# FFN weight panels quantised without GpSimd, and the first chunk, channel mix and seam reordered, in a decoder layer

**Profiler page.** The page is one execution under the profiler, slowest core; times in us unless marked ns, Lnnn a source line. Parts: engine busy times, 40 slices in busy tenths (PEclk is TensorE's granted clock), DMA queues, the critical chain, the costliest instruction groups (busy, mean ns, idle before and its releaser), DMA issues.

```text
span 457.4 us, 5623 instructions; the slowest of 8 cores (447.8 to 457.4 us)
## 1 busy us (share of the span) xinstructions
PE 390.9 (85%) x1958; PEld 309.5 (68%) x1958; DVE 346.0 (76%) x618; ACT 261.2 (57%) x515; POOL 129.5 (28%) x154
## 2 busy tenths in 40 slices
PE   0489896999969876999799999969996779999996
PEld 0367675889959755988588878837775768754542
DVE  4699897988999997994848444677769895658663
ACT  1859967777764417742744255425249786547551
POOL 3062025040113446061000000044239583432110
PEclk9979998989988896989899999987889899999999
DMA  8772070606028300363166967632674434400001
GB/s 183 229 226 77 1 231 17 183 2 183 2 57 244 114 0 1 94 205 92 31 177 194 299 236 214 189 87 55 186 195 98 112 96 126 146 1 0 26 23 46
DMA packets 26731, 53.52 MB, mean 117 GB/s; under 512 B 1232, under 2 KB 1616, under 8 KB 26704
## 3 DMA queue, kind: packets, MB, share of 16 engines
q1 hardware_dynamic: 26704, 53.18, 41.4%
HBM read 52.12 MB, written 1.05 MB: 116 GB/s over the span
## 4 chain that ended last, share of the span: by engine, by line
PE 32%; DVE 26%; ACT 15%; DMA 11%; issue 10%; POOL 4%; SPq 1%; POOLq 0%; DVEq 0%; ACTq 0%
PE ps L1785 5%; DMA raw<-in_w_down 4%; PE ps L1988 3%; PE ps L1834 3%; DMA raw<-in_w_key 2%; PE ps L1674 2%; PE ps L1859 2%; DVE tm_x_lo L1142 2%; PE ps L1675 2%; ACT tm_mx L778 2%; PE ps L1679 2%; DVE tm_ab L1227 2%; PE ps L1790 2%; DMA raw<-in_w_gate 2%; ACT tm_hT L771 2%
## 5 line engine op out<-in xcount | busy, mean ns | idle before, releaser
L1674 PE MATMUL ps<-tm_x_hi,w_hi 128*128 128x512 f32 (+2 forms) x192 | 67.0, 364 | 11.3 <-ACT tm_x_hi L798 6.9
L1675 PE MATMUL ps<-tm_x_hi,w_lo 128*128 128x512 f32 (+2 forms) x192 | 65.6, 357 | 0.0
L1125 DVE TENSOR_TENSOR w_lo<-raw,w_hi 128x2048 fp32r<-128x2048 f32 x17 | 40.0, 2355 | 27.5 <-ACT w_hi L742 27.5
L1674 PEld LDWEIGHTS ps<-tm_x_hi,w_hi 128*128 128x128 f32 x192 | 39.1, 204 | 18.7 <-issue 6.5
L1679 PE MATMUL ps<-tm_x_lo,w_hi 128*128 128x512 f32 (+2 forms) x192 | 44.8, 356 | 4.1 <-DVE tm_x_lo L1142 4.1
L742 ACT ACTIVATE w_hi<-raw 128x2048 fp32r<-128x2048 f32 x17 | 32.5, 1920 | 24.3 <-DMA raw<-in_w_value 15.1
L1675 PEld LDWEIGHTS ps<-tm_x_hi,w_lo 128*128 128x128 f32 x192 | 39.3, 204 | 4.2
L1679 PEld LDWEIGHTS ps<-tm_x_lo,w_hi 128*128 128x128 f32 x192 | 33.4, 200 | 9.7 <-DVE tm_x_lo L1142 4.8
L1785 PE MATMUL ps<-cm_x_hi,w_hi 128*128 128x512 f32 (+1 forms) x80 | 30.0, 385 | 6.2 <-DVE cm_rl L1361 4.1
L823 ACT ACTIVATE raw<-raw 128x2048 f32<-128x2048 f32 x12 | 23.0, 1919 | 18.4 <-DMA raw<-in_w_down 11.0
L666 POOL TENSOR_TENSOR ln_sc<-ln_mv,eps 128x1 f32<-128x1 f32 (+1 forms) x6 | 2.1, 350 | 100.4 <-DVE ln_mv L1435 100.4
(11 more groups left out here) (251 smaller groups left out, 1056.6 us busy)
## 6 DMA issues: line engine op xcount, KB each, us to landing
raw<-in_w_gate SPq DMA_DIRECT2D x8, 1024.0 KB, 6.9
raw<-in_w_up SPq DMA_DIRECT2D x8, 1024.0 KB, 6.7
raw<-in_w_down SPq DMA_DIRECT2D x8, 1024.0 KB, 6.9
raw<-in_w_key SPq DMA_DIRECT2D x5, 1024.0 KB, 9.3
raw<-in_w_value SPq DMA_DIRECT2D x5, 1024.0 KB, 7.5
tm_xi<-in_x SPq DMA_DIRECT2D x2, 1024.0 KB, 13.5
raw<-in_w_recept SPq DMA_DIRECT2D x2, 1024.0 KB, 8.7
raw<-in_w_q SPq DMA_DIRECT2D x2, 1024.0 KB, 6.2
```

The lines of the kernel that those rows point to most:

```text
L1125: v.tensor_tensor(w_lo[n % RING][:, :, :], raw[i % RAW][:, :, :], w_hi[n % RING][:, :, :].bitcast(F32), ALU.subtract).then_inc(lo_done, 1)
L1674: mm(out[:, 0:N[c]], w_hi[i][:, k, cols], xh[k], start=k == 0, stop=False)
L1675: mm(out[:, 0:N[c]], w_lo[i][:, k, cols], xh[k], start=False, stop=False)
```

**Starting point.**

| what | value |
|---|---|
| time, median of 2 runs | 458.59 us (458.01 to 459.17) |
| the profiled execution | 459.18 us, its span 457.4 us on the slowest core (core 3) |
| spans of the 8 cores | 447.8 to 457.4 us |
| busy: TensorE, VectorE, ScalarE, GpSimd | 390.9 (85%), 346.0 (76%), 261.2 (57%), 129.5 us (28%) |
| VectorE multiply and add of a raw panel, L1456 | x8, 1270/1496/2396 ns min/median/max |
| VectorE clamp of a raw panel, L1465 | x12, 1215/1227/1796 ns |
| GpSimd subtraction into bfloat16, L682 | x12, 1892 to 1899 ns |
| ScalarE raise of a w_down panel, L1020 | x4, 2087/2101/2102 ns |
| granted TensorE clock, 296 to 331 us | 0.81 |
| issue of the first four loads of the second FFN pass | 295.65 to 328.2 us |

**Computes.**

```python
x = x + attn(_layernorm(x))        # RWKV time mix, then channel mix
#   k, v, r = xk @ W_key, xv @ W_value, sigmoid(xr @ W_recept); wkv scan; x + r * wkv @ W_out
#   channel mix: h = rmsnorm(x); x + sigmoid(xr @ W_recept2) * (square(relu(xk @ W_key2)) @ W_value2)
x = x + xattn(_layernorm(x), ctx)  # 16 heads of 64, 128 keys, Wq, Wk, Wv, Wo, bo
x = x + ffn(_layernorm(x))         # bitlinear:

def _weight_quant(w):
    scale = 1.0 / jnp.clip(jnp.mean(jnp.abs(w)), 1e-05)
    wq = jnp.clip(jnp.round(w * scale), -1.0, 1.0) / scale
    return w + jax.lax.stop_gradient(wq - w)

def _bitlinear(x, w):
    return jnp.einsum('bsi,oi->bso', _act_quant(x), _weight_quant(w))
gate = jax.nn.silu(_bitlinear(x, w_gate))
up = _bitlinear(x, w_up)
return _bitlinear(gate * up, w_down)
```

**Modification.**

- FFN panels: ScalarE raises 8 of the 12 (4 of w_gate after queries 1, 3, 5 and 6, and the 4 of w_down), VectorE the 4 of w_up. VectorE then subtracts the magic number and clamps above in one instruction from float32 into the bfloat16 panel, and clamps below in a second instruction on the bfloat16 panel. The raw buffer is free after the first of the two. GpSimd has no part in it.
- First chunk: VectorE normalises all four tiles, ScalarE interleaves the high parts of the key operand with the transposed copies, TensorE goes over the first two key blocks by k, and three decay scans (`tm_fade`) stand among the first statistics.
- Channel mix: `x_own` lies in memory of its own and is loaded earlier; the addition of it on GpSimd stands later; the low parts of the context keys (`kv_low(0)`) come after one more block of keys.
- Seam to cross attention: the low part of weight O0 comes after the residual additions and statistics, the means of the FFN weights are formed between the second and third tile, and the layer norm runs in groups of 2, 1, 1 tiles (3, 1 before).

```diff
-    x_own, _ = fixed("x_own", [P, TT, D], F32, at)
...
+    x_own, x_own_end = fixed("x_own", [P, TT, D], F32, spare)
...
-    LN_GROUPS = [(0, 3), (3, 4)]
+    LN_GROUPS = [(0, 2), (2, 3), (3, 4)]
...
-                        sp.wait_ge(quant_done, n0 + 1)
+                        sp.wait_ge(clamp_done, n0 + 1)
...
-            sp.wait_ge(cm_T_done, 2 * KT)
             r0 = PRE * CH + HALO
             sp.dma_start(x_own[:, :, :], x[r0:r0 + OWN, :].rearrange("(t p) f -> p t f", p=P)).then_inc(own_in, 16)
 
-            sp.dma_start(bo[:, :], t["bias"]).then_inc(bo_in, 16)
             last = raw_at[("w", VAL3)]
             for i in range(early + 1, last + 1):
                 load_raw(i)
+            sp.wait_ge(cm_T_done, 2 * KT)
+            sp.dma_start(bo[:, :], t["bias"]).then_inc(bo_in, 16)
...
-            pool.wait_ge(own_in, 16)
-            for tt in range(TT):
-
-                pool.wait_ge(cm_hp_done, tt + 2)
-                g.tensor_tensor(xt[:, 1 + tt, :], xt[:, 1 + tt, :], x_own[:, tt, :], ALU.add).then_inc(base_done, 1)
             pool.wait_ge(cm_xlo_done, 4 * KT)
             for b in (vb_hi, vb_lo):
                 g.memset(b[:, :, :, :].bitcast(F32), 0.0).then_inc(kv_zeroed, 1)
+            pool.wait_ge(own_in, 16)
+            pool.wait_ge(klo_done, 3 * KT)
+            for tt in range(TT):
+
+                pool.wait_ge(cm_hp_done, tt + 2)
+                g.tensor_tensor(xt[:, 1 + tt, :], xt[:, 1 + tt, :], x_own[:, tt, :], ALU.add).then_inc(base_done, 1)
...
-            def quantised(i):
-
-                j = raw_at[("f", i)]
-
-                if i < 2 * NI:
-                    pool.wait_ge(*panel_used[FF_AFTER[i // NI]])
-                else:
-                    pool.wait_ge(pv_done, PAIRS - 2)
-                pool.wait_ge(clamp_done, i + 1)
-                g.tensor_scalar(ff_dest(i), raw[j % RAW][:, :, :], 1.0, -MAGIC, ALU.mult,
-                                ALU.add).then_inc(quant_done, 1)
-
             layernorm_scales(0, LN_GROUPS, xa_stats, Chain(pool, xa_scales))
-            quantised(0)
...
-                    if c == 0 and i % 2:
-
-                        continue
...
                                  scale=vec[:, LNW, k:k + 1]).then_inc(hT_done, 1)
                     tm_part(c, k)
+                    if c == 0 and k:
+                        tm_high(c, 0, k - 1)
...
-            tm_normalise(0)
             weight_high(K)
             tm_transposed(0)
-            tm_highs(0, 0)
+            tm_high(0, 0, KT - 1)
...
-            act.wait_ge(base_done, TT)
+            act.wait_ge(cm_T_done, 2 * KT)
...
             for i in range(PAIRS):
                 q_high(i)
+                if i in FFQ_QUERIES:
+                    raise_panel(FFQ_QUERIES.index(i))
...
                     stat.mark(v.bn_stats(st[:, i, :], xi[:, c % 2, i, :]))
+                    if c == 0 and i == 0:
+                        for m in range(3):
+                            tm_fade(m)
...
-            for i in range(1, KT, 2):
+            for i in range(KT):
                 v.tensor_scalar(xi[:, 0, i, :], xi[:, 0, i, :], sc[:, 2, i:i + 1], sc[:, 3, i:i + 1], ALU.mult,
                                 ALU.add).then_inc(hp_done, 1)
...
-            tm_fade(1)
             tm_chunk_decay(0)
             tm_statistics(2)
             tm_recurrence(0, 0)
-            tm_fade(2)
...
-            kv_low(0)
             for m in range(KT, IT):
                 cm_relu(m + KT)
-                if m == KT:
+                if m == KT + 1:
+                    kv_low(0)
...
-            for n in range(3):
-                dve.wait_ge(mag_done, NI * (n + 1))
-                v.tensor_reduce(sums[:, n, 4:5], sums[:, n, 0:4], AX_X, ALU.add).then_inc(sums_done, 1)
-
-            mlink = Chain(dve, mean_link)
-            weight_low(Q1)
-
-            dve.wait_ge(total_done, 3)
-            mlink.mark(v.tensor_scalar(mean[:, :, 0], pMean[:, 0:3], 1.0 / (D * INNER), FLOOR, ALU.mult, ALU.max))
-            mlink.settle()
-            mlink.mark(v.tensor_scalar(mean[:, :, 2], mean[:, :, 0], 1.0 / 127.0, None, ALU.mult))
-            v.reciprocal(mean[:, :, 1], mean[:, :, 0]).then_inc(mean_done, 1)
-            weight_low(O0)
...
+            for n in range(3):
+                dve.wait_ge(mag_done, NI * (n + 1))
+                v.tensor_reduce(sums[:, n, 4:5], sums[:, n, 0:4], AX_X, ALU.add).then_inc(sums_done, 1)
+            weight_low(Q1)
+            mlink = Chain(dve, mean_link)
             for tt in range(TT):
+                if tt == 2:
+                    dve.wait_ge(total_done, 3)
+                    mlink.mark(v.tensor_scalar(mean[:, :, 0], pMean[:, 0:3], 1.0 / (D * INNER), FLOOR, ALU.mult,
+                                               ALU.max))
+                    mlink.settle()
+                    mlink.mark(v.tensor_scalar(mean[:, :, 2], mean[:, :, 0], 1.0 / 127.0, None, ALU.mult))
+                    v.reciprocal(mean[:, :, 1], mean[:, :, 0]).then_inc(mean_done, 1)
                 dve.wait_ge(val_done, tt + 1)
                 dve.wait_ge(gate_done, tt + 1)
                 v.tensor_tensor(cm_acc[tt], gate[:, tt, :], cm_acc[tt], ALU.mult).then_inc(gv_done, 1)
...
             def quantise_clamp(i):
-                w = raw[raw_at[("f", i)] % RAW][:, :, :]
+                w, q = raw[raw_at[("f", i)] % RAW][:, :, :], ff_dest(i)
+                if i in ACT_RAISED:
+                    dve.wait_ge(act_up, ACT_RAISED.index(i) + 1)
+                else:
+                    dve.wait_ge(up_done, DVE_RAISED.index(i) + 1)
+
                 if i < 2 * NI:
-                    dve.wait_ge(up_done, i + 1)
+                    dve.wait_ge(*panel_used[FF_AFTER[i // NI]])
                 else:
-
-                    dve.wait_ge(late_up, i - 2 * NI + 1)
-                v.tensor_scalar(w, w, MAGIC - 1.0, MAGIC + 1.0, ALU.max, ALU.min).then_inc(clamp_done, 1)
-
-            quantise_up(0)
-            quantise_clamp(0)
+                    dve.wait_ge(pv_done, PAIRS - 2)
+                v.tensor_scalar(q, w, -MAGIC, 1.0, ALU.add, ALU.min).then_inc(clamp_done, 1)
+                dve.wait_ge(clamp_done, i + 1)
+                v.tensor_scalar(q, q, -1.0, None, ALU.max).then_inc(quant_done, 1)
+
+            weight_low(O0)
...
                 if i in FFQ_QUERIES:
-                    quantise_up(FFQ_QUERIES.index(i) + 1)
-                    quantise_clamp(FFQ_QUERIES.index(i) + 1)
+                    quantise_clamp(FFQ_QUERIES.index(i))
...
+            def tm_first_keys():
+
+                pe.wait_ge(lo_done, K + 1)
+                xh, xl = ([x_part(b, 0, 0, k) for k in range(KT)] for b in (x_hi, x_lo))
+                for k in range(KT):
+                    pe.wait_ge(xhi_done, k + 1)
+                    for m in range(2):
+                        for w in (w_hi[K], w_lo[K]):
+                            mm(pK[m], w[:, k, m * P:(m + 1) * P], xh[k], start=k == 0 and w is w_hi[K], stop=False)
+                for m in range(2):
+                    for k in range(KT):
+                        if m == 0:
+                            pe.wait_ge(xlo_done, k + 1)
+                        ins = mm(pK[m], w_hi[K][:, k, m * P:(m + 1) * P], xl[k], start=False, stop=k == KT - 1)
+                    ins.then_inc(k_done, 1)
...
-FFQ_QUERIES = [2, 3, 5]
-FFQ_EARLY = 1 + len(FFQ_QUERIES)
+FFQ_QUERIES = [1, 3, 5, 6]
+FFQ_EARLY = len(FFQ_QUERIES)
 FFQ_STEPS = [2, 6, 10, 13]
+DVE_RAISED = list(range(FFQ_EARLY, 2 * NI))
+ACT_RAISED = list(range(FFQ_EARLY)) + list(range(2 * NI, 3 * NI))
```

More of the change, by code:

```diff
@@ L207, in build_program @@
     assert at <= nc.sbuf_usable_end, (at, nc.sbuf_usable_end)
+    tm_end = at
     at = work
     cm_hp, _ = fixed("cm_hp", [P, 5, D], F32, at)
-    x_own, _ = fixed("x_own", [P, TT, D], F32, at)
     gate, _ = fixed("cm_gate", [P, TT, D], F32, at)
@@ L235, in build_program @@
     vb_lo, kv_end = fixed("xa_vb_lo", [P, PAIRS, 2, P], F32R, at)
+    spare = max(tm_end, kv_end, mx_end)
+    x_own, x_own_end = fixed("x_own", [P, TT, D], F32, spare)
+    assert x_own_end <= nc.sbuf_usable_end
     at = work
@@ L336, in build_program @@
     up_done, clamp_done, quant_done = sem("up_done"), sem("clamp_done"), sem("quant_done")
-    late_up = sem("late_up")
+    act_up = sem("act_up")
     tables_done = sem("tables_done")
@@ L650, in _ @@
                 g.memset(b[:, :, :, :].bitcast(F32), 0.0).then_inc(kv_zeroed, 1)
+            pool.wait_ge(cm_xlo_done, 4 * KT)
+            for b in (vb_hi, vb_lo):
+                g.memset(b[:, :, :, :].bitcast(F32), 0.0).then_inc(kv_zeroed, 1)
             pool.wait_ge(own_in, 16)
+            pool.wait_ge(klo_done, 3 * KT)
             for tt in range(TT):
@@ L655, in _ @@
                 g.tensor_tensor(xt[:, 1 + tt, :], xt[:, 1 + tt, :], x_own[:, tt, :], ALU.add).then_inc(base_done, 1)
-            pool.wait_ge(cm_xlo_done, 4 * KT)
-            for b in (vb_hi, vb_lo):
-                g.memset(b[:, :, :, :].bitcast(F32), 0.0).then_inc(kv_zeroed, 1)
```

(42 more changed lines are left out.)

**After the run.** The kernel now needs 0.65% less time.

The change is slightly faster: 455.39 us (16 runs, 453.94 to 457.09) against 458.01 us (15 runs, 456.72 to 461.10), a ratio of 0.9935 with a 95% interval of 0.9916 to 0.9954, about 3.0 us. Forecast were 449.0 us and at most 456.0: the sign and the range held, but the gain is a third of the one forecast.

The account below looks back on a forecast made before the run. The kernel was taken to have no single bound: TensorE busy 391 of 457 us, gains mostly where it waits for VectorE or ScalarE. Terms -1.5 - 3 - 4 - 1.5 + 0.5 = -9.5 us took 458.6 to 449.0 us, range 442.5 to 456.

Parts of the forecast that it names:

- Seam: Before cross attention: tiles taken when their value sums are ready, two normalised first, so the query projection starts earlier: -4 us.
- Softmax: Softmax stretch: four second clamps on bfloat16 add 2.4 us, given back mostly by passes no longer colliding with GpSimd: +0.5 us.
- First chunk: Kernel start: two scans move to when VectorE waited for x; interleaved high parts end ScalarE's last part little sooner: -1.5 us.
- Queries and their panels: Query projections: VectorE loses four passes of multiply and add, a raw buffer comes free without GpSimd's pass: -1.5 us.
- Channel mix: TensorE's 4.1 us wait for squared keys shrinks as low parts of the context keys come a block later: -3 us.
- counter-case on record: Softmax and queries: second clamps cost full float32 price (5 us), queries wait for later gate panels; 454 us, within 2% (0.45).

**Why the prediction was wrong in size.**

The forecast was a gain of 9.5 us from five terms. The measured gain is 3.0 us by the medians and 3.2 by the traces' means. The main cause of the gain is the seam between channel mix and cross attention (4.5 us less between the last value matmul and the first query matmul). The main cause of its small size is the softmax, which VectorE bounds and in which it gained four passes (2.8 us more). Beside it, the wait that was to go from channel mix did not go.

**Seam, forecast -4 us, measured -4.5: right.** With each tile taken as its value sums come, and the low part of O0 behind the last, the time from the last value matmul to the first query matmul fell from 13.4 to 8.9 us. With only the seam put back, the part up to the transposes took 9.1 us instead of 5.4 again, and nothing behind it made up for it: from the last value matmul to the last low part of the probabilities it was 83.7 us, 79.2 with the change and 81.5 before, in one execution of each. Without the seam, the rest of the change is a loss of 2.2 us in these stages. What the seam does to the clock of the queries (below) was not in the forecast.

**Softmax, forecast +0.5 us, measured +2.8: the first step that failed.** The price of a second clamp was right: 0.69 us on bfloat16 (half of 1.22 was the estimate), though the first one took 1.41, which makes 3.5 us for the four on core 4 instead of 2.4. The Trainium skill ("VectorE: DVE Perf Modes", the perf-mode tier table) gives 693 ns for a `tensor_scalar` of 2048 bfloat16 elements and 1227 ns in float32; the traces agree with 0.69 and 1.22 to 1.23 us. What failed was the step that passes no longer colliding with GpSimd would give most of this back. The two old passes took 13.0 us for four panels before and 12.8 after. On core 4 before, all eight of these passes overlapped GpSimd's scaling of the probabilities, which stayed, and only one of them also a subtraction (for 0.6 us). In the queries, where GpSimd scales nothing, such a credit was there: a pass that began 0.35 us into a subtraction took 2.63 us, 1.28 us alone. With the second clamp of the four w_up panels cut to a few elements the stage fell from 44.3 to 42.0 us, 41.5 before. That is the size of the loss.

**First chunk, forecast -1.5 us, measured +1.1 when channel mix begins: wrong in sign.** The scans were taken as moved from the busy stretch of the first chunk into time in which VectorE waited for x, worth up to 2.3 us. The row read for it shows two scans behind the first recurrence, of which only one moved; the other of the two that left the busy stretch stood ahead of it. In the trace they run between the first tile's statistics and those of the other three, whose data is then there:

```profile
5.56 0.70 DVE L1102 BATCH_NORM_STATS2 st<-tm_xi 128x6 f32<-128x512 f32 x1 [2.29 <-DMA tm_xi<-in_x]
6.17 3.44 DVE L1140 TENSOR_TENSOR_SCAN tm_fade<-ew,tm_pulse 128x512 f32<-128x512 f32 x3
9.53 1.85 DVE L1102 BATCH_NORM_STATS2 st<-tm_xi 128x6 f32<-128x512 f32 x3
```

This is VectorE on core 5 after the change: 3.44 us of scans, and no wait behind them. The idle time before was 1.82 and 0.43 us in pieces on core 3, less than three scans. The second oversight is that ScalarE's high parts of the key operand, now between the transposed copies, delay the last copy and so chunk 1's statistics by about 1 us (10.1 us behind the first transposes, 9.0 with them put back), where the forecast had ScalarE's last part end a little sooner. With both undone, channel mix began at 173.6 us; it began at 173.4 us before and at 174.3 to 174.5 us in three traces with the changed first chunk.

**Queries and their panels, forecast -1.5 us, measured -0.6: mis-sized, and the part that came is mostly the clock's.** The step was that VectorE loses four passes here and a raw buffer comes free sooner. TensorE's queries became 2.3 us shorter, but VectorE's first maximum came 3.4 us behind the last of them instead of 1.7, since the two clamps of the last w_gate panel and the low part of the last query stand ahead of it. With those clamps moved behind the second maximum and nothing else changed, the span from the first query matmul to the last low part of the probabilities fell from 70.3 to 69.0 us (69.6 and 70.6 us in two more traces with the changed order).

The split of the passes did not shorten the queries: with the old three passes in the new places they took 22.3 us, 22.6 with the change. The granted clock did most of it. The query stage on cores 3 and 7 before, on core 3 after the change, and on cores 4 and 5 with only the seam put back (the stretch and its length, busy time of PE, PEld, DVE, ACT and POOL, granted clock, DMA share, GB/s):

```profile
310.60:337.00 26.40, 25.48 (x96) 20.66 (x97) 19.07 (x21) 7.72 (x14) 7.58 (x7) 0.83 0.58 149
303.80:327.00 23.20, 22.27 (x96) 17.81 (x97) 17.32 (x20) 7.62 (x14) 10.03 (x6) 1.00 0.51 174
302.90:325.30 22.40, 22.01 (x95) 17.77 (x96) 16.04 (x21) 14.55 (x18) 3.28 (x3) 1.00 0.46 152
302.60:326.60 24.00, 23.96 (x95) 19.40 (x96) 15.47 (x21) 14.38 (x18) 2.28 (x2) 0.90 0.39 132
309.00:330.80 21.80, 21.80 (x95) 17.78 (x96) 15.22 (x21) 15.17 (x18) 1.20 (x1) 1.00 0.43 145
```

At full clock the stage took 23.1 and 24.0 us on two cores before and 22.4 to 22.5 on six after, so 0.7 to 1.5 us come from elsewhere; TensorE's wait there for the low parts of the queries was 0 to 1.8 us before and 0.4 us after. The rest goes with the clock, and a good part of that with the seam. Before, TensorE waited 4.2 us for the normalised tiles on core 3 (301.9 to 306.1 us), and from 304.2 us on the lower of its two clock levels, 1.2 GHz, was granted, through the transposes and into the queries:

```profile
304.00:314.50 10.50, 7.51 (x25) 6.40 (x26) 6.72 (x9) 7.76 (x13) 9.70 (x9) 0.51 0.00 0
```

Such a stretch, 3.4 to 10.3 us long, begins in this wait or within 1.5 us behind it on seven of the eight cores before and on six with the seam put back, and on none of the 48 cores of the six traces with the new seam. Cores 0 to 5 before also had 0.81 granted towards the end of the queries, and cores 4 and 5 after the change; why is open. How much of the other 0.7 to 1.5 us the new places of the passes gave was not isolated.

**Channel mix, forecast -3 us, measured -1.9: the wait that was to go did not go.** The long wait of TensorE for the squared keys was counted as gone with the low parts of the context keys a block later. Its longest piece went from 3.4 to 2.3 us, but smaller ones came up beside it: in total it is 4.2 us after 4.1 on the slowest core, 4.8 after 3.9 on core 1, and 3.2 after 3.4 on cores 4 and 7. What became shorter is the stage at a higher granted clock. Channel mix on core 4 before, and on cores 3 and 2 after the change:

```profile
172.70:291.10 118.40, 111.71 (x549) 95.23 (x550) 79.22 (x117) 61.88 (x94) 14.63 (x12) 0.95 0.55 169
175.50:294.00 118.50, 112.40 (x549) 95.28 (x550) 78.98 (x124) 62.64 (x96) 16.98 (x14) 0.95 0.48 158
173.50:288.80 115.30, 109.33 (x549) 92.34 (x550) 79.89 (x123) 62.92 (x96) 17.30 (x16) 0.99 0.49 162
```

At 0.95 the stage is as long after the change as before, and at 0.94 it was 119.8 to 120.5 us on three cores before and 120.1 us on one after. In the mean of the cores the clock of the stage was 0.93 before and 0.96 after, and 0.97 to 0.98 in two later traces of the same code, which took 117.5 us. By these traces the clock accounts for the shorter stage; no run isolated it, and what raised the clock stays open.

The errors add up: 2.6 + 1.1 - 0.5 + 0.9 + 2.3 = 6.4 us between -9.5 and -3.1, all but the seam on one side. The counter-case on record, 454 us, was close in time and right in the place of the main loss, the softmax, but not in its cause: the second clamps did not cost the float32 price, and the queries did not wait for later panels.

**What to carry to other kernels.**

Work moved onto an engine that bounds a stage costs its full duration there, even at the fastest rate; a credit for fewer collisions has to name the instruction it collided with and show that this one is gone. "Idle time" at the start of an engine's stream is usable only in front of the wait that ends it, and only up to its length: three scans of 1.15 us (3.44 in all) behind a load that has landed are a delay. Before a shorter stage is put down to an edit in it, cores with the same granted clock are to be compared: here the queries and channel mix became 2.3 and 1.9 us shorter, mostly by the clock. When one engine finishes a stage sooner, look at what the next consumer has queued ahead of its first instruction of the new stage; here the order of one pair of clamps against two maxima was worth about 1 us (0.6 to 1.6).

**What the runs showed of the hardware.**

A VectorE pass over 128 x 2048 float32 takes 1.23 us where GpSimd is idle and 1.61 to 1.71 us where it starts inside a multiply with which GpSimd scales probabilities. Where the multiply started behind the pass it was the other way round: at 331.14 us the pass took 1.27 us and the multiply 2.01 instead of 1.04 us. Timeline of VectorE, then of GpSimd, on core 4 after the change:

```profile
351.30 1.70 DVE L1452 TENSOR_SCALAR ff_wu<-raw 128x2048 bf16<-128x2048 f32 x1
...
350.88 1.04 POOL L686 TENSOR_TENSOR xa_E<-xa_E,sm 128x512 f32<-128x512 f32 x1 [1.85 <-DVE sm L1472]
```

The pass starts while the 1.04 us multiply runs until 351.92 us, and takes about 0.5 us longer, close to the 0.6 us of overlap. The Trainium skill ("SBUF — State Buffer", Who interferes with whom) states that such a pass and a GpSimd instruction take a shared port pair from each other for a whole instruction; by that rule the pass waits for the multiply, and the trace agrees with its 0.5 us. This also fits that the loss of GpSimd's subtraction gave nothing back: for the last three of the four panels on core 4 the clamps took 1.72 to 1.80 us and the multiplications 1.28 to 2.02 us before, and 1.70 and 1.61 to 1.71 us after. That is read from the rows; no run took GpSimd's multiplies away.

TensorE's granted clock fell to 0.50 for 3.4 to 10.3 us on the seven of eight cores before the change whose TensorE waited 2.7 to 5.4 us at the seam, not on the eighth with 3.2 us, and on none after the change, where the slowest core waited 0.2 us; the queries took 23.8 to 24.2 us at 0.90 to 0.91 and 21.8 to 21.9 us at 1.00 in one execution of the same code.
